# A fused graph-attention, linear-attention and ternary feed-forward layer: first rows by tile, low halves of the weights by accumulating DMA, a ternary sum over eight buffers, and the attention dots moved between one-hots

**Profile.** How to read it: one execution, slowest core, us unless ns; L and a number is a source line. 1 busy time by engine, 2 the same in 40 slices (tenths; PEclk the granted TensorE clock), 3 DMA queues, 4 the chain that set the end, 5 groups by cost and what they waited for, 6 DMA issues and landing times.

```text
span 424.3 us, 7355 instructions
## 1 busy us (share of the span) xinstructions
PE 403.9 (95%) x2498; PEld 345.0 (81%) x2498; DVE 327.5 (77%) x871; ACT 180.6 (43%) x315; POOL 106.3 (25%) x96
## 2 busy tenths in 40 slices
PE   2589999999999999999999999999999999999996
PEld 1477787798888788888888888999999888888664
DVE  7889999979859799775887995177798387647783
ACT  2664464236446554533466455244434031121371
POOL 4500000000422222222312222477665011222020
DMA  7934662411121111111211111357665000000034
GB/s 191 258 109 116 213 183 68 117 51 38 51 74 53 49 50 40 40 48 49 74 49 50 49 47 33 119 143 235 214 195 180 3 2 0 2 0 2 0 102 142
DMA packets 19747, 36.47 MB, mean 86 GB/s; under 512 B 2632, under 2 KB 3132, under 8 KB 19718
## 3 DMA queue, kind: packets, MB, share of 16 engines
q1 hardware_dynamic: 17442, 32.05, 26.3%
q10 hardware_dynamic: 2276, 4.05, 3.3%
HBM read 33.54 MB, written 2.56 MB: 85 GB/s over the span
## 4 chain that ended last, share of the span: by engine, by line
PE 88%; DVE 5%; DMA 3%; ACT 2%; SPq 1%; issue 1%; ACTq 0%; DVEq 0%
PE ps L1239 23%; PE ps L1240 23%; PE ps L1241 23%; PE ps L1545 4%; DMA x_sb<-in_x 3%; PE ps L1378 2%; PE ps L1357 2%; PE ps L1432 2%; PE ps L1246 1%; PE ps L1415 1%; PE ps L1393 1%; PE ps L1441 1%; PE ps L1265 1%; DVE k_sb L952 1%; SPq L283 1%
## 5 line engine op out<-in xcount | busy, mean ns | idle before, releaser
L348 POOL TENSOR_TENSOR w_lo<-w_raw,w_hi 128x512 fp32r<-128x512 f32 x36 | 48.0, 1339 | 215.1 <-ACT w_hi L393 125.0
L1239 PE MATMUL ps<-w_hi,act_hi 128*125 128x512 f32 x240 | 97.9, 408 | 0.7 <-ACT counts L496 0.7
L1240 PE MATMUL ps<-w_lo,act_hi 128*125 128x512 f32 x240 | 95.2, 397 | 0.0
L1241 PE MATMUL ps<-w_hi,act_lo 128*125 128x512 f32 x240 | 94.8, 395 | 0.0
L393 ACT ACTIVATE w_hi<-w_raw 128x512 fp32r<-128x512 f32 x52 | 32.6, 632 | 55.6 <-PE ps L1241 53.6
L1241 PEld LDWEIGHTS ps<-w_hi,act_lo 128*125 128x125 f32 x240 | 44.8, 186 | 11.5
L1239 PEld LDWEIGHTS ps<-w_hi,act_hi 128*125 128x125 f32 x240 | 44.9, 187 | 10.7 <-issue 0.8
L1240 PEld LDWEIGHTS ps<-w_lo,act_hi 128*125 128x125 f32 x240 | 44.8, 187 | 9.6
L1239 PE MATMUL ps<-act_hi,w_hi 128*128 128x312 f32 (+1 forms) x128 | 39.7, 310 | 0.0
L1240 PE MATMUL ps<-act_lo,w_hi 128*128 128x312 f32 (+1 forms) x128 | 39.1, 306 | 0.0
L1241 PE MATMUL ps<-act_hi,w_lo 128*128 128x312 f32 (+1 forms) x128 | 39.1, 306 | 0.0
(11 more groups left out here) (201 smaller groups left out, 840.7 us busy)
## 6 DMA issues: line engine op xcount, KB each, us to landing
w_raw<-in_weights SPq DMA_DIRECT2D x80, 256.0 KB, 2.8
f_raw<-in_ffn_weights SPq DMA_DIRECT2D x18, 256.0 KB, 3.5
f_raw<-in_ffn_weights ACTq DMA_DIRECT2D x14, 256.0 KB, 2.9
x_sb<-in_x SPq DMA_DIRECT2D x5, 448.0 KB
out<-x_sb SPq DMA_DIRECT2D x9, 224.0 KB
alr_first<-in_a_lr SPq DMA_DIRECT2D x1, 448.0 KB
bias_sb<-in_bias SPq DMA_DIRECT2D x1, 448.0 KB
x_sb<-in_x SPq DMA_DIRECT2D x5, 52.0 KB
```

Source lines behind the costliest of these rows:

```text
L348: pool.tensor_tensor(w_lo[:, s, :], w_raw[:, s, :], w_hi[:, s, :].bitcast(f32), ALU.subtract).then_inc(w_ready, 1)
L1239: pe.matmul(dst, a[0], b[0], start=first, stop=False)
L1240: pe.matmul(dst, a[0], b[1], start=False, stop=False)
L1241: return pe.matmul(dst, a[1], b[0], start=False, stop=last)
```

**Old kernel.**

- median of 3 runs: 425.3 us (425.12 to 425.94)
- profiled execution: 425.98 us, span 424.3 us
- PE busy: 403.9 us (95%)
- PEld busy: 345.0 us (81%)
- DVE busy: 327.5 us (77%)
- ACT busy: 180.6 us (43%)
- POOL busy: 106.3 us (25%)
- granted TensorE clock: 1.00 of full speed
- moved by DMA: 36.47 MB, mean 86 GB/s

**Reference program.**

```python
def _L0_gnn_ref(h, W, a_l, a_r, src, dst):         # HEADS 4, OUT_FEAT 256
    z = jnp.einsum('ni,hif->nhf', h, W)
    el = jnp.einsum('nhf,hf->nh', z, a_l)
    er = jnp.einsum('nhf,hf->nh', z, a_r)
    e = jax.nn.leaky_relu(el[src] + er[dst], 0.2)
    m = jax.ops.segment_max(e, dst, num_segments=N)
    ex = jnp.exp(e - m[dst])
    s = jax.ops.segment_sum(ex, dst, num_segments=N)
    alpha = ex / s[dst]
    out = jax.ops.segment_sum(alpha[:, :, None] * z[src], dst, num_segments=N)
    return out.reshape(N, HEADS * OUT_FEAT)

def _L0_mix_ref(x, w_qkv, w_o):                    # 16 heads of 64
    q, k, v = split(x @ w_qkv); q, k = elu(q) + 1, elu(k) + 1
    kv = jnp.einsum('bnhd,bnhf->bhdf', k, v)
    k_sum = k.sum(axis=1)
    attn = einsum(q, kv) / (einsum(q, k_sum) + 1e-6)
    return attn @ w_o

def _L0_ffn_ref(x, weight, bias):                  # weight 1024 x 1024
    w_scale = jnp.mean(jnp.abs(weight))
    q_weight = jnp.sign(weight) * (jnp.abs(weight) > 0.5 * w_scale)
    i_scale = jnp.max(jnp.abs(x)) / 127.0
    q_input = jnp.clip(jnp.round(x / i_scale), -128.0, 127.0)
    return jnp.einsum('bsk,ok->bso', q_input, q_weight) * w_scale * i_scale + bias

xn = layernorm(x)
x = x + gnn(xn, W, a_l, a_r, src, dst) + mix(xn, w_qkv, w_o)
x = x + ffn(layernorm(x), weight, bias)
```

**Modification.**

1. Weight units 0 and 1 are loaded ahead of row tile 2, and 2 and 3 ahead of row tile 3. TensorE transposes one tile and multiplies the one before it, with each of the four units as it comes. Row transposes use two pairs of banks, and 30 matmuls on zeros, in place of 6, stand ahead of the first transpose.
2. For units 7 to 51 ScalarE writes the negated high half into w_lo, and a DMA from GpSimd's queue adds the raw unit to it from HBM. Before, a subtraction on VectorE (units up to 19) or GpSimd (units 20 to 51) made it. Units 4 to 6 stay on VectorE.
3. The sum of absolute ternary weights goes through eight buffers instead of two, loaded by SyncE.
4. The places of the edges are reckoned in int16, their sum over 15 buckets is four additions instead of one strided reduction, and the columns of the counting units come from one VectorE instruction and a matmul.
5. The attention dots of the first chunk, with the low halves of z, stand between the counting one-hots instead of behind them.

```diff
+    FABS = 8
+    DLOW = QUAD + 3
...
-        upto = at("upto", [P, 1 + NB * ET], f32, AREA + 4800)
-        place = at("place", [P, NB, ET], f32, AREA + 9632)
+        upto = at("upto", [P, 2 + NB * ET], i16, AREA + 4800)[:, 1:]
+        place = at("place", [P, NB, ET], i16, AREA + 9632)
...
+        f_more = at("f_more", [128, FABS - 2, CH], f32, GAT)
...
+        def lo_count(n):
+
+            return n // QUAD - (0 if n % QUAD >= DLOW % QUAD else 1)
+
         def row_ps(t, b):
 
-            return ps[:, (5, 3, 1)[t % 3] + b, :].rearrange("p (c q) -> p c q", q=128)[:, :, :P]
+            return ps[:, (5, 3)[t % 2] + b, :].rearrange("p (c q) -> p c q", q=128)[:, :, :P]
...
-                if t == NT - 1:
-                    for s in range(QUAD):
+                if 2 <= t <= 3:
+                    for s in range(2 * t - 4, 2 * t - 2):
                         sp.dma_start(w_raw[:, s, :], weights[s]).then_inc(raw_in[s], 16)
                 for lo, hi in CUTS:
                     sp.dma_start(x_sb[lo:hi, t, :], x[t * P + lo:t * P + hi, :]).then_inc(x_in[t], 16)
 
-            def load_quad(q, z=False):
+            def load_quad(q, split=False):
                 for s in range(QUAD):
-                    if z:
-                        sp.wait_ge(w_lo_z, q * QUAD + (s + 1 - 2 * QUAD))
+                    if not split:
+                        sp.wait_ge(w_ready, q * QUAD + (s + 1 - QUAD))
+                    elif isinstance(q, int) and (q - 1) * QUAD + s < DLOW:
+                        sp.wait_ge(w_lo_z, s + 1)
                     else:
-                        sp.wait_ge(w_ready, q * QUAD + (s + 1 - QUAD))
+                        sp.wait_ge(w_neg, q * QUAD + (s + 1 - QUAD - DLOW))
                     sp.dma_start(w_raw[:, s, :], weights[ds(q * QUAD + s, 1)].rearrange("a p n -> p (a n)"))\
                       .then_inc(raw_in[s], 16)
 
 
-            for s in range(2):
-                sp.dma_start(f_raw[:, s, :], ffn_weights[s]).then_inc(f_in[s], 16)
+            def load_abs(u):
+                sp.dma_start(abs_home(u), ffn_weights[u]).then_inc(abs_in[u % FABS], 16)
+
+            load_quad(1)
+            for u in range(FABS):
+                load_abs(u)
             for lo, hi in CUTS:
                 sp.dma_start(alr_first[lo:hi].rearrange("p s a f -> p s (a f)"),
                              bass.AP(a_lr.tensor, 0, [[0, hi - lo], [D, 2], [1, CH]])).then_inc(alr_in, 16)
                 sp.dma_start(alr_last[lo:hi, :], bass.AP(a_lr.tensor, 2 * D - F, [[0, hi - lo], [1, F]])).then_inc(alr_in, 16)
             QA = EARLY // QUAD + 1
-            load_quad(1)
-            for q in range(2, 2 + ZU // QUAD):
-                load_quad(q, z=True)
-            with sp.Fori(2 + ZU // QUAD, QA) as q:
-                load_quad(q)
+            load_quad(2, split=True)
+            for u in range(FABS, NU):
+                sp.wait_ge(f_abs, u - FABS + 1)
+                load_abs(u)
+            with sp.Fori(3, QA) as q:
+                load_quad(q, split=True)
...
-            def lo_unit(s, n):
-                pool.wait_ge(w_hi_ready, n + 1)
-                pool.tensor_tensor(w_lo[:, s, :], w_raw[:, s, :], w_hi[:, s, :].bitcast(f32),
-                                   ALU.subtract).then_inc(w_ready, 1)
-
-            for s in range(QUAD):
-                lo_unit(s, s)
+            pool.iota(unit_no[:], [[0, 1]], base=0, channel_multiplier=1,
+                      allow_small_or_imprecise_dtypes=True).then_inc(consts, 1)
+            pool.memset(hops[:, 0:NB - 1:2], float(SPART)).then_inc(consts, 1)
+            pool.memset(hops[:, 1:NB - 1:2], float(512 - SPART)).then_inc(consts, 1)
+            pool.memset(hops[:, NB - 1:NB], 0.0).then_inc(consts, 1)
+
+            def lo_quad(q):
+                for s in range(QUAD):
+                    pool.wait_ge(w_hi_ready, q * QUAD + (s + 1))
+                    pool.tensor_tensor(w_lo[:, s, :], w_raw[:, s, :], w_hi[:, s, :].bitcast(f32),
+                                       ALU.subtract).then_inc(w_ready, 1)
+
+            lo_quad(0)
             pool.memset(kv_blocks[:], 0.0).then_inc(kv_zero, 1)
-            pool.wait_ge(w_lo_z, ZU)
-            pool.sem_inc(w_ready, ZU)
-            with pool.Fori(0, 2) as j:
-                for g in range(2 * KT):
-                    if g in UNIT_STEPS:
-                        pool.wait_ge(agg_free, j * UPS + (UNIT_STEPS.index(g) + 2))
-                    lo_unit(g % QUAD, j * 2 * KT + (ZU + QUAD + g))
+            for n in range(DLOW, EARLY):
+                pool.wait_ge(w_neg, n + 1 - DLOW)
+                pool.dma_start(w_lo[:, n % QUAD, :], weights[n], accum_op=ALU.add).then_inc(lo_in[n % QUAD], 16)
+            pool.wait_ge(w_neg, EARLY - DLOW)
+            pool.sem_inc(w_ready, EARLY - QUAD)
...
-                act.wait_ge(f_in[u % 2], 16 * (u // 2 + 1))
-                act.activation(f_raw[:, u % 2, :], f_raw[:, u % 2, :], ACT.Abs,
-                               accum_out=abs_sum[:, u:u + 1]).then_inc(f_abs, 1)
-                if u + 2 < NU:
-                    act.wait_ge(f_abs, u + 1)
-                    act.dma_start(f_raw[:, u % 2, :], ffn_weights[u + 2]).then_inc(f_in[u % 2], 16)
-
+                act.wait_ge(abs_in[u % FABS], 16 * (u // FABS + 1))
+                act.activation(abs_home(u), abs_home(u), ACT.Abs, accum_out=abs_sum[:, u:u + 1]).then_inc(f_abs, 1)
+
+
+            def first_hi(s):
+
+                act.wait_ge(raw_in[s], 16)
+                hi_unit(s)
 
             root(0)
             row(0)
+            first_hi(0)
             root(1)
+            split_rows(0)
+            first_hi(1)
             row(1)
-            split_rows(0)
             root(2)
-            for s in range(QUAD):
-                act.wait_ge(raw_in[s], 16)
-                hi_unit(s)
+            first_hi(2)
+            split_rows(1)
+            first_hi(3)
+            row(2)
             root(3)
-            row(2)
-            split_rows(1)
+            split_rows(2)
+            row(3)
             root(4)
-            row(3)
-            split_rows(2)
+            split_rows(3)
             row(4)
-            split_rows(3)
             split_rows(4)
-            for u in range(QUAD):
+            for u in range(2):
...
+                if not isinstance(ci, int) or ci * KT + k + QUAD >= DLOW:
+                    act.activation(w_lo[:, s, :], w_raw[:, s, :], ACT.Copy, scale=-1.0).then_inc(w_neg, 1)
...
-                if k == QUAD - 1:
-                    for u in range(QUAD, 2 * QUAD):
-                        abs_of(u)
-                elif k in (QUAD, QUAD + 1):
-                    abs_of(2 * k)
-                    abs_of(2 * k + 1)
+                for u in ((), (), (), (2, 3), (4,), (5, 6), (7,))[k]:
+                    abs_of(u)
             for nt in range(NT):
                 act.wait_ge(proj_done, nt + 1)
 
                 act.wait_ge(z_used, nt + 1)
                 act.activation(tmp[:, nt, :], ps[:P, nt, :], ACT.Copy).then_inc(bank_free, 1)
             step_split(0, KT - 1, 2)
-            abs_of(NU - 4)
-            abs_of(NU - 3)
-            act.wait_ge(route_used, NROUTE)
-            split_z(0, tmp)
-            step_split(1, 0, 3)
-            abs_of(NU - 2)
-            abs_of(NU - 1)
-            for k in range(1, KT - 1):
+            abs_of(8)
+            for k in range(KT - 1):
+                if k == QUAD:
+                    act.wait_ge(route_used, NROUTE)
+                    split_z(0, tmp)
                 step_split(1, k, 2 + (k // QUAD + 1))
+                for u in ((9, 10), (11, 12), (13, 14), (15,), (), (), ())[k]:
+                    abs_of(u)
...
-                dve.tensor_tensor(b[6], b[5], b[3], ALU.add).then_inc(ranked, 1)
+                dve.tensor_tensor(base_t[:], b[5].rearrange("p (b o) -> p b o", o=1).broadcast_to([P, NB, TWO]),
+                                  b[3].rearrange("p (b o) -> p b o", o=1).broadcast_to([P, NB, TWO]),
+                                  ALU.add).then_inc(ranked, 1)
                 dve.wait_ge(ranked, 7)
-                dve.tensor_tensor(place[:], upto[:, 1:].rearrange("p (b e) -> p b e", e=ET),
-                                  bucket[:, 6, :].rearrange("p (b o) -> p b o", o=1).broadcast_to([P, NB, ET]),
+                dve.tensor_tensor(place.rearrange("p b (e t) -> p b e t", t=TWO),
+                                  upto[:, 1:].rearrange("p (b e t) -> p b e t", e=ET // TWO, t=TWO),
+                                  base_t.rearrange("p b (o t) -> p b o t", o=1).broadcast_to([P, NB, ET // TWO, TWO]),
                                   ALU.add).then_inc(ranked, 1)
                 dve.wait_ge(ranked, 8)
                 dve.tensor_tensor(place[:], place[:], member.rearrange("p (b e) -> p b e", e=ET),
                                   ALU.mult).then_inc(ranked, 1)
-                dve.wait_ge(ranked, 9)
```

(221 more changed lines are left out.)

**Estimate beforehand.** TensorE was taken to set the time, with gains only ahead of the first projection: 425.3 us less 7.5 of early start, less 0.5 of small waits, plus about 1 of late units, gave 418 us, range 414 to 423.

**After the run.** About level: a run takes 0.33% less time than it did.

The kernel with the change takes 424.43 us (median of 20 executions, 422.83 to 429.06), the kernel before it 425.88 us in the same comparison (424.58 to 427.63, 20 executions). The ratio is 0.9967, with a 95% interval of 0.9953 to 0.9982. The change makes the kernel faster by a third of a per cent, where 418 us was forecast.

A forecast was written before the change was run, and what follows sets the result against it.

The forecast's parts named there:

- TensorE is the bound, and low halves made elsewhere shorten nothing by themselves: From 40 to 60 and 200 to 280 us: TensorE, busy 79.62 of the latter 80 us, sets the time; no gain there.
- the first projections start at about 15 us: Start of the kernel: tile 0's projections begin at about 15 us instead of 24.56 us, once its first low halves exist.
- the stage ends 7.5 us earlier: First projections of the row tiles: the last tile's four units run at about 28 to 32 us, ending about 7.5 us earlier.
- The products of tiles 1 and 2: First projections: the products of these two row tiles were to fit into the wait for the later rows.
- the last tile's statistics: Start of the kernel: the last tile's rows land near 19 us, where the fourth tile's statistics started before, 18.74 us.
- VectorE keeps up: VectorE, busy 19.69 of 20 us, loses about 12 us of work, more than the 7.5 us by which TensorE comes earlier.
- the accumulating transfers stay hidden within a slot's turn of over 14 us: Low halves by DMA: a slot is reused once in four units, over 14 us, so landings of a few microseconds stay hidden.
- The strongest way to the other side: Slower case: transfers over 10 us make TensorE wait about half a microsecond on 45 units, losing 22 us: 440 us.
- The sum: Whole kernel: 425.3 less 7.5 us early start, less 0.5 small waits, plus about 1 late units, is 418 us.
- The half microsecond gained in small waits: Term of the total, with no place in the kernel given: small waits save 0.5 us.
- the one microsecond lost in late units: Term of the total, with no place in the kernel given: late units cost about 1 us.
- The base: Whole kernel before the change: 425.3 us, the time from which the forecast's terms were taken.

**Why the prediction was wrong.**

The main cause of the small gain (424.43 us, where 418 us was forecast and 425.88 us measured before): the early start did reach the kernel, and the counting of the edges gave most of it back. TensorE reaches the counting 4.44 us earlier than before, and the counts are copied only 1.52 us earlier, because TensorE waits for VectorE's last one-hots, which cost 2.92 us. With nothing changed but the place of one wait on VectorE (for the sum of the absolute ternary weights, moved from ahead of the first counting one-hot to behind the fourth), the kernel took 421.67 us instead of 424.43 us. With the wait left alone and the attention dots moved back behind the one-hots it took 420.32 us. In both, the 108 counting matmuls ran without a wait. So each of the two was enough to repair it, and they cost the time together.

- **That TensorE is the bound, and low halves made elsewhere shorten nothing by themselves: right.** With the low halves of units 20 to 51 subtracted on GpSimd again, the kernel took 424.18 us, against 424.43 us with the accumulating DMA, within the noise.
- **That the first projections start at about 15 us and the stage ends 7.5 us earlier: the direction was right, the size was not.** The first product starts at 12.59 us, but ScalarE's first split of a unit behind the stage comes 4.96 us earlier instead of 7.5 us (33.94 against 38.90 us). The products of tiles 1 and 2 didn't fit into the wait for the later rows: TensorE had run nine of the sixty matmuls of the first products by 19.5 us. Three of the four units of tile 0 waited for their low halves, 2.7 us in all, and the last tile's statistics, which the forecast left near 19 us, came at 24.09 us. VectorE takes its work in order, and the split of tile 2 now stood ahead of them. From 19.5 us on TensorE had no gap in this stage. Of the missing 2.5 us, some 1.5 us go with TensorE's clock, which was granted at half from about 19.5 to 22.5 us: in two profiled executions where it was granted in full, the same start had its first split at 32.45 and 32.63 us. The forecast had no term for that. The other microsecond is put down to the waits for low halves and to VectorE's order by the trace alone; no run changed them.
- **That VectorE keeps up, since it loses about 12 us of work: this is the step that failed.** It lost the work (23.4 us over the span), and still gave the one-hots later. A sum of work was set against a deadline, where the order of VectorE's queue had to be followed. It was busy 13.68 us of the 20 us from 60 to 80 us, against 19.62 us before: it idled 4.14 us for the absolute sum and 2.01 us for the last routing matmuls. ScalarE delivers that sum only behind its split of a later unit, which waits for TensorE, so the wait moves with TensorE and an earlier start doesn't shorten it. The change itself had made the sum later: its last part stood behind the split of unit 12 before, and stands behind that of unit 15 now. Before, the wait stood behind the fifth one-hot, where VectorE came at 76.74 us, and ScalarE was done with the last weights at 67 us; the change put it ahead of the first, which VectorE was ready for at 66.5 us, and ScalarE was done at 70.5 us. With the old order of loads, rows and first products put back under the rest of the change the kernel took 428.63 us, slower than the kernel before (426.03 us in that comparison), with the same idle 4.14 us. Then the moved dots took 4.8 us more ahead of the last four one-hots.
- **That the accumulating transfers stay hidden within a slot's turn of over 14 us: right.** They land 4.3 us after issue at the median, 7.8 us at most. The strongest way to the other side, more than 10 us from negation to landing and 440 us, did not occur.
- **The sum:** 7.5 us of early start measured 4.96 us, and the counting took back 2.92 us, which no term had. The half microsecond gained in small waits and the one microsecond lost in late units, a net loss of 0.5 us, came out at about 0.1 us together: 0.5 us lost between the first units and the counting, 0.4 us gained behind it, where TensorE's waits for the softmax sums fell from 1.2 to 0.2 us. This makes the 1.9 us between the two profiled spans; the medians are 1.45 us apart. The base was 425.3 us in the forecast and 425.88 us in the comparison, which is another 0.6 us of the miss.

**What to carry to other kernels.**

When work is taken off an engine, walk through what is left of its queue and ask of each wait who ends it and when; a wait that used to be over when the engine came to it may not be any more, and everything behind it in the queue then stands. A result that is needed late (here the threshold, which its reader first uses at 276 us) should be waited for as late as its reader allows. And after moving a start forward, look at the next place where the bounding engine meets another one: an earlier arrival is worth only what that place lets through.

**What the runs showed of the hardware.**

TensorE's clock was the surprise. The profiled executions of the changed start fall into two kinds, with the same program text in the start: the granted clock stays at 1.00 (two of them), or it falls to 0.50 from about 19.5 to 22.5 us (two), and the products start .43 us apart instead of .23 us. The first split comes 1.3 to 1.5 us later with the fall. Over whole executions the cost is seen in the changed kernel: among its 20, three with a mean clock of 0.999 or more have a median of 423.55 us, eleven at 0.995 or 0.996 one of 424.36 us, and six at 0.992 or less one of 425.7 us. With six fillers ahead of the first transpose the profiled execution had its fall at 92 to 100 us, around TensorE's wait for one-hots (0.87, then 0.71), and the stretch from reaching the counting to its last zeroing took 0.9 us longer than in the changed kernel's profile, where the clock was full there. That the wait brings such a fall is not shown: in the two kernels that had no wait at the counting the mean clock was 0.995 or more in all 12 executions, and with the wait it went to 0.992 or less in 17 of 56 with the early start, but in none of 5 with the old one.

What decides whether it falls isn't settled. Filler matmuls in the gaps of the start left its mean at 0.996 or less in 5 of 12 executions, about as often as in one of the kernels without them (6 of 12). The kernel before is idle for longer in the same stretch (2.40 us busy of 6 from 12 to 18 us, against 3.00 us after), and its mean clock was never below 0.999 in 41 executions. Its first products ran .43 us apart anyway, until 27 us, with a granted clock of 1.00 in the records of that stretch. So the granted clock alone doesn't show a slow start; the distance between the starts of equal matmuls does.

The Trainium skill, in TensorE: Matmul & The Clock Gate, Part 1, says that "the default state is throttled, and activity releases the throttle". The trace agrees at the beginning: behind 30 fillers the first eight transposes take 1.04 us, behind six and a pause 1.90 us.

The accumulating DMA of 256 KB into on-chip memory cost GpSimd 0.86 us to issue and landed in 4.3 us at the median, while plain loads of weight units of the same size, issued by SyncE, landed in 2.9 us at the median. The Trainium skill, in DMA: Bandwidth & Descriptors, section Anatomy of one DMA, gives about 2.0 us plus the bytes over 436 GB/s for a DMA of GpSimd's queue, which makes an estimate of 2.6 us here; the measured 4.3 us decides for this kind.
